# Biased attention on one core: the order of low half and bias addition in VectorE's step

**Profile.** How to read it: one execution, slowest core, us unless ns; L and a number is a source line. 1 busy time by engine, 2 the same in 40 slices (tenths; PEclk the granted TensorE clock), 3 DMA queues, 4 the chain that set the end, 5 groups by cost and what they waited for, 6 DMA issues and landing times.

```text
span 1969.5 us, 60418 instructions
## 1 busy us (share of the span) xinstructions
PE 1749.6 (89%) x22976; PEld 1381.5 (70%) x22976; DVE 1660.6 (84%) x4353; ACT 1410.2 (72%) x3085; POOL 894.3 (45%) x1264
## 2 busy tenths in 40 slices
PE   0789997888899898998989999998999998999995
PEld 0568886777777776776767767766766776776774
DVE  6888887788888978888888888888899888989993
ACT  1487876676777767777777777777777777778772
POOL 4054433232323117676665665554554454445443
PEclk9889999999999999999999999999999999999998
DMA  3123332222323317788767777767558565666751
GB/s 119 38 71 96 89 104 80 70 94 82 101 79 98 94 51 159 171 169 183 156 173 168 168 162 165 156 162 131 151 148 180 147 136 153 153 157 169 156 131 46
DMA packets 324736, 251.97 MB, mean 128 GB/s; under 512 B 276193, under 2 KB 282849, under 8 KB 321378
## 3 DMA queue, kind: packets, MB, share of 16 engines
q1 hardware_dynamic: 322448, 239.39, 50.0%
q10 hardware_dynamic: 2002, 8.73, 2.3%
HBM read 164.18 MB, written 8.39 MB: 88 GB/s over the span
## 4 chain that ended last, share of the span: by engine, by line
PE 58%; DVE 19%; issue 10%; ACT 8%; POOL 2%; DMA 2%; DVEq 0%; POOLq 0%; ACTq 0%
PE tp L639 15%; PE tp L727 13%; PE sp L715 8%; DVE ps L1147 8%; PE sp L717 8%; PE op L751 5%; PE op L755 4%; PE op L753 4%; DVE ptl L934 3%; ACT ps L843 2%; DVE qa L934 2%; DMA pt<-hl 2%; ACT pth L797 2%; ACT qa L797 1%; DVE atl L934 1%
## 5 line engine op out<-in xcount | busy, mean ns | idle before, releaser
L797 ACT ACTIVATE pth<-tp 128x512 f16<-128x512 f32 (+3 forms) x1024 | 525.1, 516 | 294.7 <-PE tp L727 286.6
L934 DVE SCALAR_TENSOR_TENSOR ptl<-tp,pth 128x512 f16<-128x512 f32 (+3 forms) x1024 | 599.1, 586 | 4.9 <-ACT pth L797 4.8
L727 PE MATMUL tp<-ident,ps 128*128 128x128 f32 x3328 | 552.3, 279 | 46.0 <-DVE ptl L934 35.5
L1147 DVE CUSTOM_DVE_ANT_0 ps<-sp,bs,rowmin 128x512 f32<-128x512 f32 (+3 forms) x768 | 496.0, 646 | 89.9 <-PE sp L717 63.2
L715 PE MATMUL sp<-k,qa 128*128 128x512 f16 (+3 forms) x1280 | 449.0, 351 | 75.4 <-DVE rowmin L1147 72.4
L717 PE MATMUL sp<-k,qb 65*128 65x512 f16 (+3 forms) x1280 | 450.2, 352 | 0.0
L727 PEld LDWEIGHTS tp<-ident,ps 128*128 128x128 f32 x3328 | 381.0, 142 | 62.6 <-DVE ptl L934 44.9
L843 ACT ACTIVATE ps<-ps,lifted 128x1152 f32<-128x1152 f32 (+7 forms) x256 | 417.4, 1631 | 8.3
L751 PEld LDWEIGHTS op<-v,pth 128*128 128x128 f16 x3328 | 309.2, 98 | 157.4 <-DVE ptl L934 77.0
L751 PE MATMUL op<-v,pth 128*128 128x64 f16 x3328 | 402.9, 194 | 0.8 <-DVE ptl L934 0.7
L755 PE MATMUL op<-v,ptl 128*128 128x64 f16 x3328 | 399.5, 193 | 0.0
(11 more groups left out here) (129 smaller groups left out, 3229.8 us busy)
## 6 DMA issues: line engine op xcount, KB each, us to landing
bs<-in_fside_16xSxS SPq DMA_DIRECT2D x16, 1024.0 KB, 6.1
bs<-in_fside_16xSxS SPq DMA_DIRECT2D x16, 960.0 KB, 5.4
bs<-in_fside_16xSxS SPq DMA_DIRECT2D x16, 896.0 KB, 4.9
bs<-in_fside_16xSxS SPq DMA_DIRECT2D x16, 832.0 KB, 5.1
bs<-in_fside_16xSxS SPq DMA_DIRECT2D x16, 768.0 KB, 4.7
bs<-in_fside_16xSxS SPq DMA_DIRECT2D x16, 704.0 KB, 4.6
bs<-in_fside_16xSxS SPq DMA_DIRECT2D x16, 640.0 KB, 4.6
bs<-in_fside_16xSxS SPq DMA_DIRECT2D x16, 576.0 KB, 4.6
```

What stands on the lines that cost most here:

```text
L727: ins = nc.tensor.transpose(tp[:, unit_slot(n), i * P:(i + 1) * P], ps[:, row % ROWS, kb * P:(kb + 1) * P], ident[:, :])
L797: return nc.scalar.activation(dst, src, ACT.Copy, scale=scale)
L934: return nc.vector.scalar_tensor_tensor(out=dst, in0=src, scalar=scale, in1=hi_half, op0=ALU.mult, op1=ALU.subtract)
L1147: nc.vector.tensor_tensor_reduce(ps[:, row % ROWS, a:e], sp[:, q % SP, 0:e - a], bias_row(t, h, a, e), -1.0, least, ALU.add, ALU.min, rowm ...
```

**Timings so far.**

| what | before |
|---|---|
| time, median of 3 runs | 1968.76 us (1967.0 to 1968.88) |
| profiled execution: time | 1971.22 us |
| profiled execution: span | 1969.5 us |
| TensorE busy | 1749.6 us (89%) |
| VectorE busy | 1660.6 us (84%) |
| ScalarE busy | 1410.2 us (72%) |
| GpSimd busy | 894.3 us (45%) |
| chain that ended last | PE 58%, DVE 19%, issue 10%, ACT 8% |
| mean granted TensorE clock | 0.984 |

**Task.**

```python
xn = layernorm(x, g_in)
q = (xn @ Wq).reshape(b, n, H, DH).transpose(0, 2, 1, 3) * scale
kv = xn @ Wkv
k, v = (kv[..., :DH], kv[..., DH:])          # one k and v for all heads, a null row is put ahead
sim = jnp.einsum('bhid,bjd->bhij', q, k) + bias
sim = jnp.where(causal_mask, neg, sim)
sim = jnp.where(mask_p[:, None, None, :], sim, neg)
attn = jax.nn.softmax(sim, axis=-1)
out = jnp.einsum('bhij,bjd->bhid', attn, v).transpose(0, 2, 1, 3).reshape(b, n, INNER)
return x + layernorm(out @ Wo, g_out)
```

**Modification.** In VectorE's program the loop over the low halves (up to group s + 3 in tiles 0 to 3, s + 2 later) moves ahead of the additions of step s. No instruction is added, removed or resized; the other engines' programs are as they were.

```diff
             for step in range(BEGIN, len(steps)):
-                for q in pieces_at[step]:
-                    add_bias(pieces[q][3])
                 row, at = steps[max(step, 0)]
                 while next_low < len(steps) and next_low <= step + (
                         AHEAD if tile_of(row) < APART_FROM else LOW_AHEAD):
                     if on_pe(next_low):
                         p_low(next_low)
                     next_low += 1
+                for q in pieces_at[step]:
+                    add_bias(pieces[q][3])
                 if step < 0:
                     continue
```

**Outcome.** The kernel now needs 0.99% more time.

| what | before | after |
|---|---|---|
| time, median of 4 runs | 1967.88 us (1965.03 to 1968.88) | 1987.3 us (1982.29 to 1990.22) |
| ratio of the times, 95% interval | | 1.0099 (1.008 to 1.0117) |
| profiled execution, span | 1969.5 us | 1988.5 us |
| TensorE, VectorE, ScalarE busy | 1749.6, 1660.6, 1410.2 us | 1741.8, 1654.8, 1409.7 us |
| mean granted TensorE clock | 0.984 | 0.983 |

The kernel became 1.0% slower, against a forecast of 0.9% faster. The engines are busy for the same time or a little less, so the 19 us are waits, as the change had to have it. The first step is to cut the span at the tiles. A tile begins, for this, at the start of its first exponential on ScalarE, which its width gives away.

What follows compares the result with a forecast made beforehand. The prediction held that the change moves no work, so only waits between TensorE and VectorE can change. It took 1968.8 - 12 (tiles 4 to 7) - 5 (tiles 8 to 15) = 1952 us, range 1925 to 1980.

Steps and rivals of the forecast that it cites:

- Tiles 4 to 7 gain 12 us: Tiles 4 to 7: TensorE's opening transpose gets its buffer about 0.75 us earlier; about half its 25.3 us wait returns, 12 us.
- Tiles 8 to 15 gain 5 us: Tiles 8 to 15: VectorE filling its own wait outweighs an order that suits TensorE worse; 5 us of gain.
- the new order suits TensorE worse where VectorE is late: Tiles 8 to 15: scores precede P times V, so a 0.38 us wait behind the scores becomes one ahead of them.
- VectorE fills its own wait: Tiles 8 to 15: VectorE, waiting 12.1 us for scores, does a low half whose input is nearly always there; less often late.
- The wait at P times V: Tiles 8 to 15: TensorE waits at P times V for the low half, 25.2 us in 300.
- The way to a slower kernel, near 2000 us through ScalarE: Tiles 8 to 15: low half waits for ScalarE, late additions hold scores; some 50 us added; slower by over 0.2%: 0.28.
- Tiles 0 to 3, which I had counted as nothing: Tiles 0 to 3: they wait little, so no gain or loss was counted.

**Why the prediction was wrong.**

The forecast was 1952 us, 17 us faster; measured is 1987.3 us, 19 us slower, outside the range of 1925 to 1980.

- **Tiles 4 to 7 gain 12 us: right in kind, too small.** The transpose that opens TensorE's step waited for the buffer that the low half frees, and with the low half first that wait fell from 35.1 to 8.3 us. With the new order in these tiles alone the kernel took 1946.3 us against 1964.9, 18.5 us less. The term was half of that wait as it stood in a stretch of 300 us (25.3 us), and I didn't scale it to the 439.6 us of the stage. Scaled, half of the wait is 18.5 us, which fits the measured gain, though I had only guessed the half.
- **Tiles 8 to 15 gain 5 us: wrong, and the main cause of the outcome.** With the new order in these tiles alone the kernel took 1997.3 us, 32.4 us more. The step that failed is the balance between "the new order suits TensorE worse where VectorE is late" and "VectorE fills its own wait". Both happened: one group of additions, the later pieces of a row, waited 37.3 us for scores in place of 63.2 over the whole span. But I set the two against each other as averages. A filled wait can be worth something only where TensorE later waits for VectorE, and in most steps it doesn't: in tiles 8 to 15 only 129 of 888 scores waited for an addition, even after the change. VectorE is late behind a side operation, such as a query's low half that had to wait for ScalarE; then TensorE stands at the scores, waiting for the very next addition, and the change put a low half (0.69 us at 512 columns) ahead of it. This is the main cause: with the new order only in the 164 of the 896 steps of these tiles that come behind a side operation, the kernel took 2003.9 us, 39.1 us more; with it in the other 732 steps alone 1967.5 us, 2.6 us more.
- **Why a low half in front hurts there.** TensorE's program has the scores ahead of P times V. The addition frees the score buffer, the low half feeds P times V. When both are late, addition first lets the scores run under the low half; low half first leaves P times V ready behind blocked scores. This was shown by crossing the orders: with P times V also moved ahead of the scores in the matching steps, the loss fell from 39.1 to 10.0 us, and with that move alone, VectorE in its old order, the kernel lost 33.7 us. Both speak against a loss through later exponentials on ScalarE: the first has VectorE's additions late and most of the loss gone, the second has them in their old place and loses. The Trainium skill, on the page "PSUM — Partial Sum Buffer" (Engine vs sequencer instructions), says that VectorE's queue is strictly first in, first out and that matmuls start in program order. The trace agrees: in tiles 8 to 15 P times V waited 0.8 us for low halves after the change, while scores waited 98.3 us in front of them; in one place looked at closely, a low half ended at 1666.74 us and the P times V that reads it started at 1667.91, behind scores that were held until 1667.47.
- **The wait at P times V: misread.** I counted TensorE's wait there for the low half (25.2 us in 300) as time that the new order would move ahead of the scores. It was a wait of the weight loads. In the same 300 us the matmuls of that group show no wait for the low half, and over tiles 8 to 15 the loads waited 77.0 us for the low half and the matmuls stood idle 0.8 us, since the scores were still running above them. Removing it gave nothing: with the new order in the 732 steps alone it fell from 77.0 to 37.2 us, and the kernel took 2.6 us more. Ahead of the forecast I had told readers that a wait on a weight load holds the matmul behind it too; these rows show that it need not, while earlier matmuls are still running.
- **The way to a slower kernel, near 2000 us through ScalarE: right in its last link only.** (Its own terms, 50 us lost and 12 gained, sum to 2007 us.) I feared that the low half would wait for ScalarE, held by an exponential. That wait rose from 4.8 to 7.0 us in the whole span, too little. The link that each late addition holds the next scores is what happened, but the lateness comes from VectorE's side operations, not from the low half's own input. The order of size (50 us lost in tiles 8 to 15) was near the 32.4 measured, for the wrong reason, and I gave it too little chance.

What stays open: with both orders changed the kernel still loses 10 us. With the new order only behind side operations it lost more than with it everywhere in tiles 8 to 15 (39.1 against 32.4 us, intervals that just touch); if that is real, the steps don't add up, and no run says how they act on each other. Tiles 0 to 3, which I had counted as nothing, took 226.4 us in the one trace of the kernel after against 222.5 to 223.8 us in seven traces with the old order there; the cause of that is open.

**What to carry to other kernels.**

When two engines walk one list of steps, compare the order in which one produces within a step with the order in which the other consumes, before you change either. In this kernel the crossed orders lost 34 and 39 us, and the order counted just where the producer was late; find those places (here behind the side work, 164 of 896 steps) before weighing averages. Cut the span into stages first: one edit gained 18.5 us in one stage and lost 32.4 us in another, because TensorE waits for something else there. And on TensorE take the idle time from the matmul rows too; the idle time of the weight loads includes what running matmuls hide.

**What the runs showed of the hardware.**

I had not expected how much of a weight load's wait can be free: 77.0 us of it in tiles 8 to 15 stood beside 0.8 us of idle time on the matmuls of the same group, and it fell to 37.2 us in one run and to 1.5 us in another, without either kernel being faster in these tiles. Whether a matmul's recorded length holds some of such a wait isn't shown. TensorE's busy time fell by 3.8 us in tiles 8 to 15 with these waits gone, but by 4.0 us in tiles 4 to 7 as well, where no weight load of P times V had waited for a low half and the granted clock rose from 0.98 to 1.00.
